# Rank ties and gate parts of the router on VectorE instead of GpSimd, and the side steps of the last two chunks at nearer slots

## The chip, the cores and the metric

The kernel runs on one core of a Trainium2 chip. The metric is the device time of one execution in microseconds. Three runs of the kernel before gave 2157.25 to 2158.16 us, median 2157.73.

## The reference

The input is x, four images of 128 channels by 64 x 64, in float32. Layer 0 is attention over all 4096 positions of an image with a group norm ahead of it and a residual behind it; layer 1 takes the positions as tokens, adds a local attention without softmax, and then a mixture of eight experts of which each token uses two.

```python
# layer 0: full attention over N = 4096 positions of each image
h = group_norm(x, norm_w, norm_b)
q, k, v = h @ Wq + bq, h @ Wk + bk, h @ Wv + bv
attn = softmax(q k^T * C ** -0.5)
x = x + (attn @ v) @ Wo + bo
# layer 1: tokens t, local attention in blocks of 256 with a halo of 255, no softmax
t = tokens(x)
t = t + window_attention(layer_norm(t))
# mixture of experts
n = layer_norm(t)
router_probs = softmax(n @ router_w + router_b)          # 8 experts
top_p, top_i = top_k(router_probs, 2)
top_p = top_p / sum(top_p)
t = t + sum_k top_p[k] * (n @ expert_w[top_i[k]] + expert_b[top_i[k]])
```

## The kernel before

The 16384 queries are taken in 32 chunks of 512 (eight chunks for each image). A chunk has 16 slots: in each, TensorE makes the scores of 128 queries against 1024 keys (`scores`, three products of float16 halves, L958), VectorE takes their extreme (`take_max`, L706), ScalarE the exponential (L461), and five slots later ScalarE and VectorE split the weighted probabilities into a high and a low half (L472, L716), which a DMA turns. Twelve slots after its first scores the value products of the chunk begin (`values`, L976 to L978), 16 of them, one for each slot. They add up in the bank psO, which ScalarE empties at the end of a chunk into zg (`copy_heads`, L479). The next chunk's value products wait for that copy.

Everything behind layer 0's attention is made of side steps. The table SIDE_AT gives each slot a pair (n, j): n a chunk's number, j from 0 to 15. Each engine has a function `side(n, j)` that issues, behind the slot's main work, the steps due in it. A step has a lag and a j: with lag 3 the step of chunk n - 3 is issued in (n, j). The local attention of a chunk has lags 1 and 2, the router and the gate lag 3, the experts lag 4. So in each slot the engines work at one chunk's scores, another's values, and side steps of up to four others. Each engine issues its instructions in this order; between engines only semaphores hold them together.

The gate of a chunk runs so: TensorE makes logits (`router`, L1032, j = 9), VectorE scales them and compares each expert's logit with each other's (`gate_logits`, j = 10; `gate_compare`, L790 for greater and L791 for equal, j = 11). GpSimd breaks ties (`break_ties`, L360 and L363, j = 11): equal logits count for the one of the lower number. VectorE sums the ranks, masks and normalises (`gate_weights`, L797 to L804, j = 12). GpSimd scales the weights and splits them into three bfloat16 parts (`gate_parts`, L371 to L380, j = 13). TensorE turns them (`turn_gates`, L1045, j = 15), ScalarE stores them as gT (`store_gates`, L541). In the expert loop (lag 4, j = 0 to 8) each expert's gate is spread over the partitions by a product with sel (`spread_gate`, L1056), VectorE multiplies it into the tokens (`gate_input`, L814), and TensorE adds the expert's product (`expert`, L1060). `result` (L820) and the store follow at j = 9 and 10.

The logits, the turned gates and the spread gates all go through one PSUM bank, ps2. So the router of a chunk waits until the expert loop of the chunk before is done with it.

The last scores are in slot 517 of 589, the last value products in slot 529. The 60 slots behind them hold side steps only, and are as long as these steps take one after the other.

The functions that the diff touches stand below with their line numbers.

Of the kernel before, what the change touches and what calls it, by code (L numbers as in the profile page):

```python
# [5 lines left out]
def conv_attn_hybrid_kernel(nc, x, norm_w, norm_b, wq, bq, wk, bk, wv, bv_rows, wo, bo,  # L6
# [9 lines left out]
    P = 128  # L16
# [34 lines left out]
    with ctx:  # L51
# [154 lines left out]
        END = side_slot(NALL + 3) + 11  # L206
# [30 lines left out]
        def has(n, lag):  # L237
            return lag <= n < NALL + lag
# [4 lines left out]
        def _(sp):  # L243
# [35 lines left out]
            for slot in range(END):  # L279
                if slot - DELAY in SCORE_AT:  # L280
                    turn(*SCORE_AT[slot - DELAY])
                if slot in LOAD_AT:
                    load_x(*LOAD_AT[slot])
                if slot in SIDE_AT:
                    n, j = SIDE_AT[slot]
                    if j == 10 and has(n, 4):
                        store(n - 4)
                if slot in RESIDUAL_AT:
                    load_residual(RESIDUAL_AT[slot])
# [23 lines left out]
        def _(pool):  # L313
# [44 lines left out]
            def break_ties(m):  # L358
                pool.wait_ge(compared, m + 1)
                nc.gpsimd.tensor_tensor(equal[:, :, :], equal[:, :, :],  # L360
                                        lower[:, :].unsqueeze(1).to_broadcast([P, 4, E * E]), ALU.mult).then_inc(tie_step, 1)
                pool.wait_ge(tie_step, m + 1)
                nc.gpsimd.tensor_tensor(above[:, :, :], above[:, :, :], equal[:, :, :], ALU.add).then_inc(tied, 1)  # L363

            def gate_parts(m):
                pool.wait_ge(weighed, m + 1)
                if m:
                    pool.wait_ge(gates_turned, m)
                part = [gparts[:, :, :].rearrange("p a (r n) -> p a r n", n=GROW)[:, :, :, q * E:(q + 1) * E]
                        for q in range(GPARTS)]  # L370
                nc.gpsimd.tensor_tensor(gt4[:, :, GPARTS, :], gt4[:, :, 0, :],  # L371
                                        rsm[1][:, 3, :].unsqueeze(2).to_broadcast([P, 4, E]), ALU.mult).then_inc(part_step, 1)
                pool.wait_ge(part_step, 4 * m + 1)
                nc.gpsimd.tensor_copy(part[0], gt4[:, :, :, :]).then_inc(part_step, 1)
                pool.wait_ge(part_step, 4 * m + 2)
                nc.gpsimd.tensor_tensor(gr[:, :, :, :], gt4[:, :, :, :], part[0], ALU.subtract).then_inc(part_step, 1)
                pool.wait_ge(part_step, 4 * m + 3)
                nc.gpsimd.tensor_copy(part[1], gr[:, :, :, :]).then_inc(part_step, 1)
                pool.wait_ge(part_step, 4 * m + 4)
                nc.gpsimd.tensor_tensor(part[2], gr[:, :, :, :], part[1], ALU.subtract).then_inc(parted, 1)  # L380

            def side(n, j):
                if has(n, 1):
                    if j == 0:
                        residual(n - 1)
                    if j == 1:
                        ln_mean(0, n - 1)
                    if j == 3:
                        ln_rsqrt(0, n - 1)
                    if j == 9:  # L390
                        mask_edges(n - 1)
                if has(n, 3):
                    if j == 0:
                        ln_mean(1, n - 3)
                    if j == 5:
                        ln_rsqrt(1, n - 3)
# [7 lines left out]
            for slot in range(END):  # L404
# [4 lines left out]
                if slot in SIDE_AT:  # L409
                    side(*SIDE_AT[slot])  # L410

        @block.scalar
        def _(act):
# [105 lines left out]
            def scale_window(m, tiles_added):  # L519
                act.wait_ge(window_added, 2 * tiles_added)  # L520
# [22 lines left out]
            def side(n, j):  # L543
                if has(n, 1):
                    if j == 1:
                        ln_sums(0, n - 1)
                    if j == 2:
                        ln_squares(0, n - 1, y)
                    if j == 5:
                        ln_scale(n - 1)  # L550
                    if j == 6:
                        ln_store(n - 1)
                    if j == 9:
                        l1_query(n - 1)
                if has(n, 2):
                    if j == 12:
                        scale_window(n - 2, min(n, NALL))
                if has(n, 3):
                    if j == 0:
                        ln_sums(1, n - 3)  # L560
                    if j == 3:
                        ln_squares(1, n - 3, waste)
                    if j == 10:
                        exp_logits(n - 3)
                    if j == 15:
                        store_gates(n - 3)
# [3 lines left out]
            for slot in range(END):  # L570
# [19 lines left out]
                if slot in SIDE_AT:  # L590
                    side(*SIDE_AT[slot])

        @block.vector
        def _(dve):
# [167 lines left out]
            def l1_residual(m):  # L762
                dve.wait_ge(attended, m + 1)
                v.tensor_tensor(t1[:, m % 2, :], ps0[:, :], tt[:, m % 2, :], ALU.add).then_inc(t1_ready, 1)
# [9 lines left out]
            def gate_logits(m):  # L774
# [3 lines left out]
                link(v.tensor_tensor(lg[:, :, :], ps2[:, 0:4 * E].rearrange("p (a n) -> p a n", a=4),  # L778
# [28 lines left out]

            def gate_input(m, e):
# [5 lines left out]
                v.tensor_tensor(zg[:, e % 2, :], ps2[:, :], t1[:, m % 2, :], ALU.mult).then_inc(gated, 1)  # L814

            def result(m):
# [3 lines left out]
                v.tensor_tensor(ob[:, :], ps1[:, :], t1[:, m % 2, :], ALU.add).then_inc(result_ready, 1)  # L820

            def side(n, j):
                if has(n, 4):
                    if j < E:
                        gate_input(n - 4, j)
                    if j == 9:
                        result(n - 4)
                if has(n, 1):
                    if j == 3:
                        ln_seed(0, n - 1)  # L830
                    if j in (7, 8):
                        l1_keys_values(n - 1, j - 7)
                    if j in (10, 11):
                        add_windows(n - 1, j - 10)
                if has(n, 3):
                    if j == 5:
                        ln_seed(1, n - 3)
                    if j == 10:
                        gate_logits(n - 3)
                    if j == 11:  # L840
                        gate_compare(n - 3)
                    if j == 12:
                        gate_weights(n - 3)
                if has(n, 2) and j == 13:
                    l1_residual(n - 2)
# [323 lines left out]
```

## Time and profile before

| | |
|---|---|
| median of three runs | 2157.73 us |
| profiled execution | 2158.72 us |
| its span, first to last instruction | 2156.7 us |
| TensorE matmuls busy | 2017.3 us, 94% |
| VectorE busy | 1804.2 us, 84% |
| ScalarE busy | 1598.5 us, 74% |
| GpSimd busy | 584.7 us, 27% |
| mean granted TensorE clock | 0.988 of full speed |

Engines in the rows: PE is TensorE, DVE is VectorE, ACT is ScalarE, POOL is GpSimd, SP is SyncE. A row of the page or of the trace has the line of the kernel, the operation, and what is written from what (`out<-in`, by tile names without their numbers). "idle before" is time in which the engine stood still just before such an instruction, and the arrow names what ended it. A profiled execution is one run, so its numbers are compared with its own time, 2158.72 us.

### The profile page before, as it was taken

The numbers are of one execution on the slowest core, as the hardware profiler recorded it, in microseconds if no ns is written. First come the engines' busy times: TensorE is split into PE (matmuls) and PEld (weight loads), VectorE is DVE, ScalarE is ACT, GpSimd is POOL, SyncE is SP. The second block draws the span as 40 slices with busy tenths as digits, with TensorE's granted clock in tenths as the row PEclk, the third lists the DMA queues.
The fourth block names the chain that finished last, engine by engine and source line by source line (L and its number), as shares of the span: only waits on it lengthen the run. The fifth ranks groups of instructions, "written<-read, shape, count | busy, mean of one in ns | idle before, by whom it ended". The sixth has DMA issues, their size and how long they took to land.

```text
span 2156.7 us, 34939 instructions
## 1 busy us (share of the span) xinstructions
PE 2017.3 (94%) x11815; PEld 1284.1 (60%) x11903; DVE 1804.2 (84%) x3204; ACT 1598.5 (74%) x3122; POOL 584.7 (27%) x1704
## 2 busy tenths in 40 slices
PE   3889999999999999999999999999999999999976
PEld 1455666665666666665666666666566666666642
DVE  4888888898888888888888988889888888888834
ACT  3787887778777777888678887777877777788620
POOL 0011123322223222322223332232222233323332
PEclk9999999999999999999999999999999999999987
DMA  2798887776787778887677888887768877778800
GB/s 68 127 174 159 157 157 147 145 140 126 138 155 146 145 151 149 158 151 136 121 139 150 152 152 156 155 146 136 121 133 148 153 148 141 147 150 145 157 23 15
DMA packets 1083173, 297.47 MB, mean 138 GB/s; under 512 B 1068156, under 2 KB 1070684, under 8 KB 1082996
## 3 DMA queue, kind: packets, MB, share of 16 engines
q1 hardware_dynamic: 1080224, 293.94, 73.1%
q8 instruction: 95, 1.56, 0.3%
q10 hardware_dynamic: 2772, 1.31, 0.3%
q14 instruction: 82, 0.67, 0.1%
HBM read 18.35 MB, written 8.39 MB: 12 GB/s over the span
## 4 chain that ended last, share of the span: by engine, by line
PE 48%; DVE 21%; ACT 16%; issue 9%; POOL 5%; DMA 1%; SPq 0%; DVEq 0%; ACTq 0%; POOLq 0%
PE psS L958 14%; DVE probs L706 9%; PE ps L1060 7%; ACT probs L461 7%; PE psO L976 5%; PE psO L978 5%; PE psO L977 5%; ACT split L472 4%; DVE split L716 4%; PE ps L1014 3%; PE ps L1004 2%; PE ps L1056 2%; ACT y L499 2%; POOL rsm L306 1%; DVE zg L814 1%
## 5 line engine op out<-in xcount | busy, mean ns | idle before, releaser
L461 ACT ACTIVATE probs<-psS,nb,sc 128x1024 f32<-128x1024 f32 x512 | 613.6, 1198 | 252.5 <-DVE probs L706 252.1
L716 DVE SCALAR_TENSOR_TENSOR split<-probs,weight,split 128x1024 f16<-128x1024 f32 x512 | 675.2, 1319 | 91.6 <-ACT split L472 85.9
L706 DVE TENSOR_SCALAR_CACHE_REDUCE probs<-psS,nsc 128x1024 bf16<-128x1024 f32 x512 | 655.2, 1280 | 102.7 <-PE psS L958 94.9
L472 ACT ACTIVATE split<-probs,weight 128x1024 f16<-128x1024 f32 x512 | 586.2, 1145 | 88.3 <-POOL weight L337 87.1
L976 PE MATMUL psO<-turned_p,vh 128*128 128x256 f16 x2048 | 559.7, 273 | 24.1 <-ACT zg L479 24.1
L977 PE MATMUL psO<-turned_p,vh 128*128 128x256 f16 x2048 | 559.2, 273 | 0.0
L978 PE MATMUL psO<-turned_p,vl 128*128 128x256 f16 x2048 | 559.2, 273 | 0.0
L958 PE MATMUL psS<-kh,qh 128*128 128x512 f16 x1024 | 305.8, 380 | 10.2 <-ACT probs L461 7.2
L958 PE MATMUL psS<-kh,ql 128*128 128x512 f16 x1024 | 306.0, 380 | 0.0
L958 PE MATMUL psS<-kl,qh 128*128 128x512 f16 x1024 | 305.9, 380 | 0.0
L1060 PE MATMUL ps<-zg,ew_s 128*128 128x512 f32 x512 | 268.3, 607 | 11.5 <-DVE zg L814 9.0
L976 PEld LDWEIGHTS psO<-turned_p,vh 128*128 128x128 f16 x2048 | 201.1, 98 | 116.7 <-ACT zg L479 37.9
L328 POOL TENSOR_TENSOR prod<-rowsum,rescale 128x4 f32<-128x4 f32 x128 | 31.0, 242 | 877.8 <-ACT probs L461 877.8
L977 PEld LDWEIGHTS psO<-turned_p,vh 128*128 128x128 f16 x2048 | 200.8, 98 | 83.4 <-issue 16.5
L978 PEld LDWEIGHTS psO<-turned_p,vl 128*128 128x128 f16 x2048 | 200.8, 98 | 23.6
L814 DVE TENSOR_TENSOR zg<-ps,t 128x512 f32<-128x512 f32 x256 | 174.4, 681 | 36.7 <-PE ps L1056 35.3
L958 PEld LDWEIGHTS psS<-kh,qh 128*128 128x128 f16 x1024 | 98.2, 98 | 144.0 <-issue 92.9
L958 PEld LDWEIGHTS psS<-kh,ql 128*128 128x128 f16 x1024 | 100.5, 98 | 121.8 <-issue 1.7
L958 PEld LDWEIGHTS psS<-kl,qh 128*128 128x128 f16 x1024 | 100.4, 98 | 121.5 <-issue 1.3
L302 POOL TENSOR_TENSOR rsm<-rsm 128x4 f32<-128x4 f32 x192 | 62.3, 325 | 169.4 <-DVE rsm L296 159.4
L1060 PEld LDWEIGHTS ps<-zg,ew_s 128*128 128x128 f32 x512 | 97.8, 196 | 14.8 <-issue 3.7
L461 ACT ACTIVATION_READ_ACCUMULATOR probs<-psS,nb,sc 128x1 f32 x512 | 98.4, 192 | 0.0
(175 smaller groups left out, 2331.2 us busy)
## 6 DMA issues: line engine op xcount, KB each, us to landing
h<-x_in SPq DMA_DIRECT2D x32, 256.0 KB, 4.2
turned_p<-split SPq DMA_TRANSPOSE x512, 4.3
tt<-x_in SPq DMA_DIRECT2D x32, 256.0 KB, 3.8
out<-ob SPq DMA_DIRECT2D x32, 256.0 KB, 3.1
ew_s<-expert_w ACTq DMA_DIRECT2D x1, 512.0 KB
wkv_s<-l_wkvT ACTq DMA_DIRECT2D x1, 128.0 KB
bkv_s<-l_bkv_rows ACTq DMA_DIRECT2D x1, 128.0 KB
turned_p<-c_sel ACTq DMA_DIRECT2D x1, 96.0 KB
```

The source lines that it names most:

```text
L302: eng.tensor_tensor(s[1], s[3], s[3], ALU.mult).then_inc(step, 1)
L461: nc.scalar.activation(probs[:, k % RP, :], bank("scores", k), ACT.Exp, scale=sc[:, :], bias=nb[:, t % 2, g:g + 1], accum_out=rowsum[:, t ...
L472: nc.scalar.activation(split[:, k % RH, 0, :], probs[:, k % RP, :], ACT.Copy, scale=weight[:, t % 2, g:g + 1]).then_inc(high_split, 1)
L706: v.tensor_scalar(probs[:, k % RP, 0:KG // 2].bitcast(bf16), bank("scores", k), nsc[:, :], None, ALU.mult, ALU.min, accum_out=nb[:, t % 2, ...
L716: v.scalar_tensor_tensor(split[:, k % RH, 1, :], probs[:, k % RP, :], weight[:, t % 2, g:g + 1], split[:, k % RH, 0, :], ALU.mult, ALU.sub ...
L814: v.tensor_tensor(zg[:, e % 2, :], ps2[:, :], t1[:, m % 2, :], ALU.mult).then_inc(gated, 1)
L958: last = mm(dst[:, half * T:(half + 1) * T], q[:, n % 2, query], key[:, at:at + T], start=first, stop=final)
L976: mm(dst, vh[:, kt, :], high, start=(kt == 0), stop=False)
L977: mm(dst, vh[:, kt, :], low, start=False, stop=False)
L978: last = mm(dst, vl[:, kt, :], high, start=False, stop=(kt == KT - 1))
L1014: last = mm(ps0[:, 0:3 * P], k3[:, 2 * i + u, :], v3[:, 2 * i + u, :, :].rearrange("p a n -> p (a n)"), start=(u == 0), stop=(u == 1))
L1060: mm(ps1[:, :], ew_s[:, e, :], zg[:, e % 2, :], start=False, stop=(e == E - 1)).then_inc(expert_done, 1)
```

## The change

Two things change.

`break_ties` and `gate_parts` are the same instructions as before, issued by VectorE instead of GpSimd. Ties come directly behind the comparison in the slot of j = 11; parts come in the slot of j = 13, behind that slot's maximum and split and ahead of `l1_residual`.

The fixed (lag, j) of the side steps become a table STEPS, and a second table CLOSER gives the last two chunks other places. Chunk 30's router, logits, comparison, weights, parts and turn move from j = 9 to 15 of lag 3 to j = 6 to 10. Chunk 31's second attention stage moves from j = 12 to 15 of lag 2 to j = 0 to 2, its router and gate from lag 3 into j = 11 to 15 of lag 2, its expert loop to nine slots behind the start of chunk 30's loop. END, the number of slots, falls by seven. For these two chunks the logits and turned gates go to a bank of the scores (psS) instead of ps2, and chunk 31's tokens are put in h. Some waits are added that these places need; two of them hold in all chunks: `spread_gate` also waits for gates_stored, and `l1_attend` for summed.

```diff
+        STEPS = {"residual": (1, 0), "turn0": (1, 1), "squares0": (1, 2), "norm0": (1, 3), "scale0": (1, 5), "back0": (1, 6),
...
+        CLOSER = {LAST - 1: {"router": (3, 6), "logits": (3, 7), "compare": (3, 8), "weights": (3, 9), "parts": (3, 9),
+                             "gates": (3, 10), "store_gates": (3, 10)},
+                  LAST: {"sums": (2, 0), "attend": (2, 1), "turn1": (2, 2), "sums1": (2, 4), "squares1": (2, 6),
...
+        def t1_of(m):
+            return t1[:, m % 2, :] if m < LAST else h[:, 0:T]
+
+        def gate_bank(m):
+
+            return ps2 if m < LAST - 1 else psS[:, 0, 0:T]
...
-                    if j == 11:
-                        break_ties(n - 3)
-                    if j == 13:
-                        gate_parts(n - 3)
...
             def store_gates(m):
                 act.wait_ge(gates_turned, m + 1)
-                nc.scalar.activation(gT[:, :], ps2[:, 0:T // 2].bitcast(bf16), ACT.Copy).then_inc(gates_stored, 1)
...
+                if m >= LAST - 1:
+                    act.wait_ge(gate_spread, E * m)
+                nc.scalar.activation(gT[:, :], gate_bank(m)[:, 0:T // 2].bitcast(bf16), ACT.Copy).then_inc(gates_stored, 1)
...
+            def break_ties(m):
+                dve.wait_ge(compared, m + 1)
+                v.tensor_tensor(equal[:, :, :], equal[:, :, :],
+                                        lower[:, :].unsqueeze(1).to_broadcast([P, 4, E * E]), ALU.mult).then_inc(tie_step, 1)
+                dve.wait_ge(tie_step, m + 1)
+                v.tensor_tensor(above[:, :, :], above[:, :, :], equal[:, :, :], ALU.add).then_inc(tied, 1)
+
+            def gate_parts(m):
+                dve.wait_ge(weighed, m + 1)
+                if m:
+                    dve.wait_ge(gates_turned, m)
...
+                v.tensor_tensor(gt4[:, :, GPARTS, :], gt4[:, :, 0, :],
+                                        rsm[1][:, 3, :].unsqueeze(2).to_broadcast([P, 4, E]), ALU.mult).then_inc(part_step, 1)
+                dve.wait_ge(part_step, 4 * m + 1)
+                v.tensor_copy(part[0], gt4[:, :, :, :]).then_inc(part_step, 1)
+                dve.wait_ge(part_step, 4 * m + 2)
+                v.tensor_tensor(gr[:, :, :, :], gt4[:, :, :, :], part[0], ALU.subtract).then_inc(part_step, 1)
+                dve.wait_ge(part_step, 4 * m + 3)
+                v.tensor_copy(part[1], gr[:, :, :, :]).then_inc(part_step, 1)
+                dve.wait_ge(part_step, 4 * m + 4)
+                v.tensor_tensor(part[2], gr[:, :, :, :], part[1], ALU.subtract).then_inc(parted, 1)
...
+                if "compare" in due:
+                    gate_compare(due["compare"])
+                    break_ties(due["compare"])
+                if "weights" in due:
+                    gate_weights(due["weights"])
+                if "parts" in due:
+                    gate_parts(due["parts"])
+                if "attend" in due:
+                    l1_residual(due["attend"])
...
             def router(m):
                 pe.wait_ge(t1_ready, m + 1)
                 pe.wait_ge(centred_stored, 3)
-                if m:
+                if m >= LAST - 1:
+                    pe.wait_ge(probs_made, SLOTS * NALL)
+                    pe.wait_ge(gates_stored, m)
+                elif m:
                     pe.wait_ge(gated, E * m)
...
             def spread_gate(m, e):
-                if e:
+                if m or e:
                     pe.wait_ge(gated, E * m + e)
+                pe.wait_ge(gates_stored, m + 1)
                 mm(ps2[:, :], sel[:, e, :], gT[:, :], start=True, stop=True).then_inc(gate_spread, 1)
```

How the change moves instructions shows in the order of each engine. First VectorE in the middle of a chunk, before: the comparison with equal (L791), the next slot's maximum (L706) and split (L716), the rank (L797).

```order
L791 TENSOR_TENSOR y<-lg 128x256
L706 TENSOR_SCALAR probs,nb<-psS,nsc 128x1024
L716 SCALAR_TENSOR_TENSOR split<-probs,weight,split 128x1024
L722 RECIPROCAL inverse<-total 128x1
L797 TENSOR_REDUCE rank<-y 128x32
```

The same place after (L788 is now the comparison, L703 the maximum, L713 the split, L794 the rank):

```order
L788 TENSOR_TENSOR y<-lg 128x256
L807 TENSOR_TENSOR y<-y,lower 128x256
L810 TENSOR_TENSOR y<-y 128x256
L703 TENSOR_SCALAR probs,nb<-psS,nsc 128x1024
L713 SCALAR_TENSOR_TENSOR split<-probs,weight,split 128x1024
```

The two tie steps stand ahead of the next slot's maximum. Two slots on, VectorE before, from the last step of the weights (L804) to the residual (L764):

```order
L804 TENSOR_TENSOR gt<-gt,er 128x4x24
L706 TENSOR_SCALAR probs,nb<-psS,nsc 128x1024
L716 SCALAR_TENSOR_TENSOR split<-probs,weight,split 128x1024
L764 TENSOR_TENSOR t<-ps,tt 128x512
L706 TENSOR_SCALAR probs,nb<-psS,nsc 128x1024
```

And after (L801 is the last step of the weights, L818 to L827 the parts, L761 the residual):

```order
L801 TENSOR_TENSOR gt<-gt,er 128x4x24
L703 TENSOR_SCALAR probs,nb<-psS,nsc 128x1024
L713 SCALAR_TENSOR_TENSOR split<-probs,weight,split 128x1024
L818 TENSOR_TENSOR gt<-gt,rsm 128x4x8
L821 CAST gparts<-gt 128x16x8
L823 TENSOR_TENSOR gr<-gt,gparts 128x128
L825 CAST gparts<-gr 128x16x8
L827 TENSOR_TENSOR gparts<-gr,gparts 128x16x8
L761 TENSOR_TENSOR t<-ps,tt 128x512
L703 TENSOR_SCALAR probs,nb<-psS,nsc 128x1024
```

Five steps stand between the split and the residual, ahead of the next maximum. The third place is TensorE near the end, before: from the last expert products of chunk 29 (L1060) over chunk 30's router (L1032), chunk 31's attend (L1022), the turns (L1045, L986) to chunk 30's expert loop (L1051, L1056).

```order
L1060 MATMUL ps<-zg,ew_s 128x512 x2
L1032 MATMUL ps<-rw_s,t 128x8 x4
L1022 MATMUL ps<-q,mcur 128x256 x2
L1045 MATMUL ps<-identb,gparts 128x128 x4
L986 MATMUL ps<-ident,t 128x128 x4
L1051 MATMUL ps<-gT,eb_s 128x512
L1056 MATMUL ps<-gT,sel 128x512 x2
```

After, the same stretch (L1094 is the expert product, L1063 the router, L1076 the turn of the gates, L1084 the bias and L1090 the spread gate of chunk 30's loop):

```order
L1063 MATMUL psS<-rw_s,t 128x8 x4
L1090 MATMUL ps<-gT,sel 128x512
L1094 MATMUL ps<-zg,ew_s 128x512 x2
L1076 MATMUL psS<-identb,gparts 128x128 x4
L1063 MATMUL psS<-rw_s,h 128x8 x4
L1076 MATMUL psS<-identb,gparts 128x128 x4
L1084 MATMUL ps<-gT,eb_s 128x512
L1090 MATMUL ps<-gT,sel 128x512 x2
```

Chunk 30's router now stands inside chunk 29's loop, and the router and the turned gates of chunk 31 stand ahead of chunk 30's loop; the attend and the turn of chunk 31 moved further forward, into the first rounds of chunk 29's loop.

## Rows read from the trace of the kernel before

**Rows 1.** The page, first part: busy us of each engine (share) xinstructions.

```profile
PE 2017.3 (94%) x11815; PEld 1284.1 (60%) x11903; DVE 1804.2 (84%) x3204; ACT 1598.5 (74%) x3122; POOL 584.7 (27%) x1704
```

**Rows 2.** Who waited for whom, whole run: us in total, times, longest.

```profile
PE psO L976 <- ACT zg L479: 24.1, 28, 1.9
```

**Rows 3.** Chain of waits, 1191 to 1206 us: start, us, what.

```profile
1191.33 0.34 DVE y L791
...
1195.17 0.02 issue
...
1198.81 1.29 DVE probs L706 x2
...
1204.41 0.68 ACT zg L479
```

**Rows 4.** Timeline of that chunk: start, us, engine, line, operation, tiles, shape, [idle before].

```profile
1191.24 0.42 DVE L791 TENSOR_TENSOR y<-lg 128x256 f32<-128x256 f32 x1
...
1191.67 1.28 DVE L706 TENSOR_SCALAR_CACHE_REDUCE probs<-psS,nsc 128x1024 bf16<-128x1024 f32 x1
...
1192.74 0.72 POOL L363 TENSOR_TENSOR y<-y 128x256 f32<-128x256 f32 x1
...
1192.88 1.67 DVE L716 SCALAR_TENSOR_TENSOR split<-probs,weight,split 128x1024 f16<-128x1024 f32 x1
...
1195.38 1.03 PE L1022 MATMUL ps<-q,mcur 128*128 128x256 f32 x4
...
1197.01 1.28 DVE L716 SCALAR_TENSOR_TENSOR split<-probs,weight,split 128x1024 f16<-128x1024 f32 x1
...
1200.12 1.20 ACT L461 ACTIVATE probs<-psS,nb,sc 128x1024 f32<-128x1024 f32 x1 [0.67 <-DVE probs L706]
...
1202.98 0.59 PE L958 MATMUL psS<-kh,qh 128*128 128x512 f16 x2
...
1205.14 0.28 PE L976 MATMUL psO<-turned_p,vh 128*128 128x256 f16 x1 [0.70 <-ACT zg L479]
```

**Rows 5.** VectorE by line: busy us, mean ns of one | idle before.

```profile
L780 DVE TENSOR_TENSOR lg<-lg,rb_s 128x32 f32<-128x32 f32 x32 | 6.2, 192 | 1.1
...
L635 DVE TENSOR_TENSOR turned_p<-turned_p,eb_s 96x128 f32<-96x128 f32 x1 | 0.3, 289 | 0.0
...
L634 DVE CAST eb_s<-turned_p 96x128 bf16<-96x128 f32 x1 | 0.2, 223 | 0.0
```

**Rows 6.** Timeline of the tail, 2106 us to the end.

```profile
2106.70 0.20 POOL L302 TENSOR_TENSOR rsm<-rsm 128x4 f32<-128x4 f32 x1 [8.87 <-DVE rsm L296]
...
2109.75 0.20 POOL L308 TENSOR_TENSOR rsm<-rsm 128x4 f32<-128x4 f32 x1
...
2112.03 0.73 POOL L360 TENSOR_TENSOR y<-y,lower 128x256 f32<-128x256 f32 x1 [2.09 <-DVE y L791]
...
2113.59 0.42 DVE L797 TENSOR_REDUCE rank<-y 128x32 f32<-128x256 f32 x1 [1.64 <-POOL y L363]
...
2115.04 0.24 POOL L371 TENSOR_TENSOR gt<-gt,rsm 128x32 f32<-128x32 f32 x1 [1.48 <-DVE gt L804]
...
2117.06 0.61 PE L1045 MATMUL ps<-identb,gparts 128*128 128x128 bf16 x4 [4.02 <-POOL gparts L380]
...
2118.76 0.63 PE L1056 MATMUL ps<-gT,sel 128*128 128x512 bf16 x1
...
2124.45 0.69 DVE L814 TENSOR_TENSOR zg<-ps,t 128x512 f32<-128x512 f32 x1 [0.80 <-PE ps L1056]
...
2129.16 0.69 DVE L814 TENSOR_TENSOR zg<-ps,t 128x512 f32<-128x512 f32 x1 [0.48 <-PE ps L1056]
...
2140.19 0.63 PE L1056 MATMUL ps<-gT,sel 128*128 128x512 bf16 x1
...
2151.70 0.69 DVE L814 TENSOR_TENSOR zg<-ps,t 128x512 f32<-128x512 f32 x1 [0.48 <-PE ps L1056]
...
2153.61 0.69 DVE L820 TENSOR_TENSOR ob<-ps,t 128x512 f32<-128x512 f32 x1 [1.22 <-PE ps L1060]
```

More of the change, by code:

```diff
@@ L284, in _ @@
                 if slot in SIDE_AT:
-                    n, j = SIDE_AT[slot]
-                    if j == 10 and has(n, 4):
-                        store(n - 4)
+                    due = DUE.get(SIDE_AT[slot], {})
+                    if "store" in due:
+                        store(due["store"])
                 if slot in RESIDUAL_AT:
@@ L819, in result @@
                     dve.wait_ge(stored, 16 * m)
[L820 to L845, printed above, removed]
+                v.tensor_tensor(ob[:, :], ps1[:, :], t1_of(m), ALU.add).then_inc(result_ready, 1)
@@ new lines, in side @@
+            def side(due):
+                for e in range(E):
+                    if f"spread{e}" in due:
+                        gate_input(due[f"spread{e}"], e)
+                if "result" in due:
+                    result(due["result"])
+                if "norm0" in due:
+                    ln_seed(0, due["norm0"])
+                if "pair0" in due:
+                    l1_keys_values(due["pair0"], 0)
+                if "pair1" in due:
+                    l1_keys_values(due["pair1"], 1)
+                if "block0" in due:
+                    add_windows(due["block0"], 0)
+                if "block1" in due:
+                    add_windows(due["block1"], 1)
+                if "norm1" in due:
+                    ln_seed(1, due["norm1"])
+                if "logits" in due:
+                    gate_logits(due["logits"])
+                if "compare" in due:
[7 more added lines that the diff above has]
+                    l1_residual(due["attend"])
@@ L1019, in l1_attend @@
                 pe.wait_ge(window_scaled, m + 1)
+                if m:
+                    pe.wait_ge(summed[1], m)
                 pe.wait_ge(l1_q_stored, m + 1)
@@ new lines, in side @@
+            def side(due):
+                if "bias" in due:
+                    expert_bias(due["bias"])
+                for e in range(E):
+                    if f"spread{e}" in due:
+                        spread_gate(due[f"spread{e}"], e)
+                    if e and f"expert{e - 1}" in due:
+                        expert(due[f"expert{e - 1}"], e - 1)
+                if f"expert{E - 1}" in due:
+                    expert(due[f"expert{E - 1}"], E - 1)
+                if "router" in due:
+                    router(due["router"])
+                if "gates" in due:
+                    turn_gates(due["gates"])
+                if "turn0" in due:
+                    turn_tokens(0, due["turn0"], tt[:, due["turn0"] % 2, :], layer0_out)
+                if "back0" in due:
+                    turn_norm(due["back0"])
+                if "pair0" in due:
+                    l1_keys_values(due["pair0"], 0)
+                if "pair1" in due:
+                    l1_keys_values(due["pair1"], 1)
+                if "queries" in due:
+                    l1_queries(due["queries"])
+                if "block0" in due:
+                    l1_block(due["block0"], 0)
+                if "block1" in due:
+                    l1_block(due["block1"], 1)
+                if "attend" in due:
+                    l1_attend(due["attend"])
+                if "turn1" in due:
+                    turn_tokens(1, due["turn1"], t1_of(due["turn1"]), t1_ready)
```

173 lines of the change are left out of this document (69 added, 104 removed).

## The prediction

> **What bounds the kernel now.** I read the busy line of the page first: TensorE is busy 94% of the span, VectorE 84%, GpSimd 27% [rows 1]. That looks like a kernel with room on VectorE, and the question is whether the room lies where the new instructions go. So next comes what TensorE waits for: its largest repeated wait is the first value product of a chunk (psO, line 976) for ScalarE's copy of the heads (zg, L479), 24.1 us in 28 waits [rows 2]. There are 31 such places (every chunk but the first), so only three do without it. The chain of waits around one of them says what lies behind the copy [rows 3]: comparisons on VectorE (L791), three maxima with the splits and weights between them up to 1198.81, then ScalarE, whose queue ends in the copy at 1204.41. No TensorE piece stands in the chain between 1191.33 and 1205.14. The timeline of the same chunk says that the product starts at 1205.14 after 0.70 us idle behind that copy [rows 4]. In that stretch VectorE is never free: maximum, split, small steps, maximum, split, one behind the other. The mean of 84% is made elsewhere in the chunk.
>
> That is where the change puts its work: the tie steps come right behind L791, the gate parts right behind the split at 1197.01. Both are ahead of the maximum at 1198.81.
>
> **Ties, per chunk.** Off GpSimd: two instructions, hidden, since VectorE does a maximum and a split meanwhile. On VectorE: two of 128x256 like L791 (0.42 us), each waiting for the one before. Between dependent steps the chain has pieces of 0.02 [rows 3], so with what lies around them such steps start 0.45 apart. Today the maximum starts 0.43 behind L791's start (1191.24 to 1191.67); then it starts 0.45 + 0.45 + 0.40 = 1.30 behind it. Cost +0.87. From below 0.7 (pitch 0.34, as the chain has it for L791, if the waits cost nothing), from above 1.0.
>
> **What GpSimd gives back.** The split that runs beside GpSimd's L363 takes 1.67 us, the next one 1.28 [rows 4]. With L363 gone I take 0.38 off. Bounds 0 (another GpSimd step moves in, or the stretch had another cause) and 0.48. The Trainium skill says of this (SBUF, "Who interferes with whom") that a VectorE instruction with two inputs in SBUF and a GpSimd instruction that reads SBUF exclude each other for a whole instruction. The row agrees in kind, with 0.39 us. By the same page the parts on GpSimd should stretch a split too; the split at 1197.01 beside them has its plain 1.28, so I credit nothing for those.
>
> **Parts, per chunk.** Five dependent steps behind the split: one of 128x32 like L780 (0.19), two casts of 128x128 like L634 (0.22), two subtractions like L635 (0.29) [rows 5]; each plus 0.03 to the next, and the last overlaps its follower by some 0.08: 0.22 + 0.25 + 0.32 + 0.25 + 0.21 = 1.25. The casts write blocks of eight elements and may run no faster than the subtractions: +0.14. I take 1.30. Bounds 1.0 and 1.6 (each step as long as the largest). Behind them in VectorE's queue wait the residual L764 (its reader on TensorE stands two slots further on in the plan, later than the shift) and the maximum at 1198.81, for which ScalarE waits already.
>
> **Sum of a chunk:** 0.87 - 0.38 + 1.30 = 1.79 us for the maximum at 1198.81, and by the chain the same for the exponential, the heads' copy and the product. TensorE may stop a little earlier too: the scores at 1202.98 stand 1.66 us behind the end of the exponential that frees their bank (1200.12 + 1.20), which comes 1.79 later; but what it loses there it doesn't wait at 1205.14 again, so the shift is still 1.79. From there to the next chunk's comparison everything follows TensorE, and nothing returns the shift. Bounds of a chunk: 0.7 + 1.0 - 0.48 = 1.2, and 1.0 + 1.6 - 0 = 2.6.
>
> **How many chunks.** The gate of chunk m runs four chunks later in this place, so chunks 4 to 31 pay: 28, less the three with no wait. 25 x 1.79 = 44.8. The three have slack of unknown size; between 0 and 1.8 each I take 0.5: 1.5. Steady part: +46.3.
>
> **The tail.** After the last products it is one chain. Today the expert loops of chunks 30 and 31 start at 2118.76 and 2140.19, and the last result ends at 2154.30 (2153.61 + 0.69) [rows 6]: 21.4 + 14.1 us. From the loop of 29 to that of 30 it is a period of the same kind with a turn and an attend more; I take 22.2. Each gate there goes VectorE, GpSimd, VectorE, GpSimd, TensorE with nobody else at work; L360 to L797 is 1.56 us and becomes 0.87, L371 to L1045 is 2.02 and becomes 1.30: 1.4 saved per chunk. Then the closer steps. Chunk 31's attend, turn and router and chunk 30's router enter the loop of chunk 29, and both gates come ahead of the loop of chunk 30:
> - loop of 29: about 11.5 as today (2140.19 to 2151.70), +3 for attend, turn and router (near 1 each, as L1022), +1 for logits that wait for the inverse root;
> - gate of 30: from the end of the Newton steps (2109.95) to L1045 (2117.06) 7.1, less 1.4, less 0.6 as the logits need no new router: 5.1;
> - chunk 31: seed 0.6 and Newton 3.25 (2106.70 to 2109.95), its gate 5.7, then turn and store (2117.06 to 2118.76) 1.7: 11.3.
> Together 31.9 against 22.2: +9.7. The loops of 30 and 31 then run without a gap: 10.4 to the start of the last gated input (2118.76 to 2129.16), 1.2 to the first of chunk 31, seven rounds of 1.18 (2124.45 to 2129.16 is four), 2.6 from the last (2151.70) to the end, and 0.7 for the result and the store of gates between: 23.2 against 35.5, -12.3. Most of it is that the second loop has no gate in front; the rest that eight rounds of 1.18 are 9.4, where the loop of chunk 31 by itself takes 11.5. With chunk 29's own 1.4: tail = 9.7 - 12.3 - 1.4 = -4. Bounds -10 and +1: the additions in loop 29 may fall into waits of TensorE, or the second loop run no quicker than the one alone.
>
> The waits added on TensorE (gates_stored before each spread, summed before attend) hold nothing back: both were set some slots earlier. Lines 1032 and 1045 of the last two chunks write into the scores' banks, which nobody needs any more by then. The table DUE names the same slots as before for chunks 0 to 29.
>
> **Sum.** 2158.7 (the profiled execution, span 2156.7) + 46.3 - 4 = 2201; the median of the runs lies 1.0 below that execution, so 2200.
>
> **Rivals.**
> - *VectorE has room* (faster). Place: between L791 and the maximum at 1198.81. If VectorE could catch up there before anyone needs its result, the 28 chunks cost 0 and only the tail counts: 2157.7 - 4 = 2154. For it: 84% busy, and TensorE's scores at 1202.98 stand 1.66 us behind the exponential they need. Against: the heads' copy isn't 1.66 late, it is waited for. It decides from the point where the copy's lateness falls under zero, i.e. if the added time per chunk were under 0 net, or the wait at L976 were made by the product before it. The Trainium skill would push the same way (Perfetto Trace Analysis, "Optimizing GPSIMD Operations": prefer other engines to GpSimd where possible); its neighbouring section, "Optimizing Scalar/DVE Operations", says to move work off a saturated VectorE, which is the reading that these rows support.
> - *Half absorbed.* Only the parts or only the ties reach the copy (say TensorE's run ahead grows in the rest of the chunk): about 0.9 a chunk, 25 x 0.9 - 4 = +19: 2176. For it: rows near the three chunks without wait show that slack exists somewhere; against: in the other 25 none stands in the chain.
> - *More than the sum.* Steps on VectorE at the upper bounds, and the stretched split remaining: 2.6 x 25 + 3 x 1.8 - 2 = +68: 2226. For it: casts with a strided output don't occur on VectorE before.
> - *No change*: the shift returns for another reason and the tail gives its upper bound 1: within 0.2%.
>
> **Chances.** Forecast 0.70 (2188 to 2212), more than the sum 0.09, half absorbed 0.11, VectorE has room 0.07, no change 0.03. What three runs can tell from no change is about 0.2%, 4 us. So faster 0.07, same 0.03, slower 0.90. The range takes in the chunk's bounds only partly: from 1.2 x 25 - 8 = +22, 2180, to 2.2 x 25 + 1 = +56, 2214. What is left out is the first rival, part of the second and most of the third.
>
> **What would show it.** In the profile after: VectorE about 70 us busier (2.2 x 32), GpSimd less by more than that, as its steps are longer; TensorE's wait at the first value product for the heads' copy grown from 24 us by up to 45, with a part of it moved to scores and attend; the maximum two places behind the comparison 1.8 us later against its scores; the split in between at 1.28. In the tail: two expert loops back to back, the last with rounds of 1.18 throughout. The prediction is wrong if a chunk's period (L791 to the next chunk's) stays what it is, or if that wait of TensorE doesn't grow; then VectorE wasn't the last to end there.

## The result, and the profile after

The kernel after takes 2232.15 us (median of 4 runs, 2231.02 to 2233.16), the kernel before beside it 2157.94 (4 runs, 2157.25 to 2158.84): a ratio of 1.0346, 95% interval 1.0334 to 1.0359. It is 74 us slower. The forecast was 2200 in a range of 2180 to 2214: the direction is right, the size is 32 us short and outside the range.

The profiled execution took 2233.16 us, its span 2231.2. First the busy line of the page after (busy us of each engine, share, instructions; before in [rows 1]):

```profile
PE 2048.8 (92%) x11816; PEld 1294.4 (58%) x11903; DVE 1856.6 (83%) x3428; ACT 1599.7 (72%) x3122; POOL 461.4 (21%) x1480
```

From its list of waits the row that answers to [rows 2] (total us, times, longest):

```profile
PE psO L1002 <- ACT zg L475: 58.3, 28, 2.2
```

VectorE has 52 us more work, GpSimd 123 less. The wait of the first value product for the heads' copy has grown by 34 us in the same 28 places. And there is a number that shouldn't move: TensorE does the same products, but is busy for 31.5 us more (2017.3 before). Products became slower.

Next the timeline of the chunk that [rows 3] and [rows 4] show for before. VectorE between the comparison (now L788) and the maximum (L703):

```profile
1233.17 0.42 DVE L788 TENSOR_TENSOR y<-lg 128x256 f32<-128x256 f32 x1
...
1233.63 0.42 DVE L807 TENSOR_TENSOR y<-y,lower 128x256 f32<-128x256 f32 x1
...
1234.09 0.42 DVE L810 TENSOR_TENSOR y<-y 128x256 f32<-128x256 f32 x1
...
1234.43 1.28 DVE L703 TENSOR_SCALAR_CACHE_REDUCE probs<-psS,nsc 128x1024 bf16<-128x1024 f32 x1
...
1235.63 1.28 DVE L713 SCALAR_TENSOR_TENSOR split<-probs,weight,split 128x1024 f16<-128x1024 f32 x1
...
1240.57 0.18 DVE L818 TENSOR_TENSOR gt<-gt,rsm 128x32 f32<-128x32 f32 x1
...
1240.79 0.23 DVE L821 CAST gparts<-gt 128x128 bf16<-128x128 f32 x1
...
1241.05 0.29 DVE L823 TENSOR_TENSOR gr<-gt,gparts 128x128 f32<-128x128 f32 x1
...
1241.38 0.23 DVE L825 CAST gparts<-gr 128x128 bf16<-128x128 f32 x1
...
1241.64 0.29 DVE L827 TENSOR_TENSOR gparts<-gr,gparts 128x128 bf16<-128x128 f32 x1
...
1242.45 1.28 DVE L703 TENSOR_SCALAR_CACHE_REDUCE probs<-psS,nsc 128x1024 bf16<-128x1024 f32 x1
...
1248.78 0.28 PE L1002 MATMUL psO<-turned_p,vh 128*128 128x256 f16 x1 [2.19 <-ACT zg L475]
```

The tie steps (L807, L810) stand 0.46 apart behind L788, the maximum 1.26 behind L788 (0.43 before); the split that took 1.67 beside GpSimd's step takes 1.28; the five parts run from 1240.57 to 1241.93. The value product behind waits 2.19 us where it waited 0.70. So far the sum's picture holds, down to tenths.

What the sum lacks is seen one chunk on. The same product, the same wait, from the timeline of TensorE in the next chunk:

```profile
1311.75 0.40 PE L1002 MATMUL psO<-turned_p,vh 128*128 128x256 f16 x1 [2.19 <-ACT zg L475]
1311.94 0.42 PE L1003 MATMUL psO<-turned_p,vh 128*128 128x256 f16 x1
1312.15 0.42 PE L1004 MATMUL psO<-turned_p,vl 128*128 128x256 f16 x1
```

The two behind the value product of 1248.78, in the chunk before:

```profile
1248.90 0.27 PE L1003 MATMUL psO<-turned_p,vh 128*128 128x256 f16 x1
1249.01 0.27 PE L1004 MATMUL psO<-turned_p,vl 128*128 128x256 f16 x1
```

The products start some 0.2 us apart in the one chunk, 0.11 in the other. The windows view of the two stretches behind the two waits, with what each engine was busy and, third from the right, the granted TensorE clock:

```profile
1248.78:1252.20 3.42, 3.37 (x23) 2.31 (x25) 3.00 (x6) 3.42 (x11) 0.64 (x3) 1.00 1.03 219
1311.78:1315.20 3.42, 3.20 (x14) 2.12 (x16) 2.40 (x4) 3.42 (x12) 0.63 (x3) 0.50 1.20 283
```

After the one wait the clock stays at full speed (2.4 GHz) and 23 products of TensorE fall into the stretch, after the other it is at half (1.2 GHz) and there are 14. The lower clock begins 0.03 us after the wait's end here; over the nineteen places it is from 0.1 ahead of it to 1.4 behind it.

**Chunk by chunk.** A period is the time from one chunk's comparison to the next one's; each of the 28 (chunks 4 to 31) is set against the same period before. Two of them, behind 1233.17, in the timeline of after and then of before, where the first begins at 1191.24 [rows 4]:

```profile
1296.14 0.42 DVE L788 TENSOR_TENSOR y<-lg 128x256 f32<-128x256 f32 x1
...
1360.72 0.42 DVE L788 TENSOR_TENSOR y<-lg 128x256 f32<-128x256 f32 x1
```

```profile
1252.51 0.42 DVE L791 TENSOR_TENSOR y<-lg 128x256 f32<-128x256 f32 x1
...
1313.84 0.42 DVE L791 TENSOR_TENSOR y<-lg 128x256 f32<-128x256 f32 x1
```

62.97 for 61.27, and 64.58 for 61.33: the second is the one with the half clock at 1311.78. They fall into two classes. In nine the clock stays full: typically +1.71 us (61.21 to 62.92). In nineteen there is one stretch of 3.41 us at half clock: typically +3.39 (61.20 to 64.58). Together +78.9. Nineteen stretches of 3.41 us are 64.8 us at half clock, and half of that is lost where TensorE is what everything waits for: 32.4. The rest, 46.5, is the shift. The kernel before has no such stretch in these periods. From the last steps 4.7 us come back, so that the account is 46.5 + 32.4 - 4.7 = 74.2, as measured.

### The profile page after: what moved, and what is told of

Read it like the earlier page. It is cut to its first block, busy times and chain, and to the rows that moved or that the text cites. A ratio compares the mean times of both kernels' runs of the same rounds, so it can differ in the third digit from the quotient of the medians.

```text
span 2231.2 us, 35200 instructions
## 1 busy us (share of the span) xinstructions
PE 2048.8 (92%) x11816; PEld 1294.4 (58%) x11903; DVE 1856.6 (83%) x3428; ACT 1599.7 (72%) x3122; POOL 461.4 (21%) x1480
## 4 chain that ended last, share of the span: by engine, by line
PE 47%; DVE 22%; ACT 14%; issue 10%; POOL 4%; DMA 1%; SPq 0%; DVEq 0%; ACTq 0%; POOLq 0%
PE psS L984 14%; DVE probs L703 7%; PE ps L1094 6%; ACT probs L457 6%; PE psO L1002 5%; PE psO L1004 5%; PE psO L1003 5%; DVE split L713 5%; ACT split L468 3%; PE ps L1040 3%; PE ps L1030 2%; PE ps L1090 2%; ACT y L495 2%; POOL rsm L332 1%; DVE zg L835 1%
## 5 line engine op out<-in xcount | busy, mean ns | idle before, releaser
L703 DVE TENSOR_SCALAR_CACHE_REDUCE probs<-psS,nsc 128x1024 bf16<-128x1024 f32 x512 | 655.2, 1280 | 128.9 <-PE psS L984 121.4
L713 DVE SCALAR_TENSOR_TENSOR split<-probs,weight,split 128x1024 f16<-128x1024 f32 x512 | 664.0, 1297 | 87.1 <-ACT split L468 83.4
L1002 PE MATMUL psO<-turned_p,vh 128*128 128x256 f16 x2048 | 564.4, 276 | 58.3 <-ACT zg L475 58.3
L1004 PE MATMUL psO<-turned_p,vl 128*128 128x256 f16 x2048 | 565.6, 276 | 0.0
L984 PE MATMUL psS<-kh,qh 128*128 128x512 f16 x1024 | 313.2, 388 | 13.0 <-ACT probs L457 9.9
L1094 PE MATMUL ps<-zg,ew_s 128*128 128x512 f32 x512 | 264.9, 600 | 11.1 <-DVE zg L835 9.0
L835 DVE TENSOR_TENSOR zg<-ps,t 128x512 f32<-128x512 f32 x248 | 169.2, 682 | 25.7 <-PE ps L1090 24.3
L1094 PEld LDWEIGHTS ps<-zg,ew_s 128*128 128x128 f32 x512 | 96.4, 193 | 11.8 <-DVE zg L835 2.3
```

What stands on the lines that cost most here:

```text
L703: v.tensor_scalar(probs[:, k % RP, 0:KG // 2].bitcast(bf16), bank("scores", k), nsc[:, :], None, ALU.mult, ALU.min, accum_out=nb[:, t % 2, ...
L713: v.scalar_tensor_tensor(split[:, k % RH, 1, :], probs[:, k % RP, :], weight[:, t % 2, g:g + 1], split[:, k % RH, 0, :], ALU.mult, ALU.sub ...
L835: v.tensor_tensor(zg[:, e % 2, :], ps2[:, :], t1_of(m), ALU.mult).then_inc(gated, 1)
L984: last = mm(dst[:, half * T:(half + 1) * T], q[:, n % 2, query], key[:, at:at + T], start=first, stop=final)
L1002: mm(dst, vh[:, kt, :], high, start=(kt == 0), stop=False)
L1004: last = mm(dst, vl[:, kt, :], high, start=False, stop=(kt == KT - 1))
```

## The experiments

The theory after the result: the shift of VectorE's queue is what was forecast; what came on top is TensorE's clock, which falls behind the longer wait. The rivals: that the added waits or the nearer slots cost something, that only the sum of the VectorE work was too low, or that the heads' copy needn't wait for the exponential ahead of it. Ratios are to the kernel before, with their 95% intervals, and "half clock" counts the stretches in the 28 periods.

**The nearer slots without the move.** The kernel after, with ties and parts back on GpSimd; the added waits stay. The cuts of code here and below are shortened, and the remarks behind # are added.

```diff
-                    break_ties(due["compare"])        # vector
-                if "parts" in due:
-                    gate_parts(due["parts"])          # vector
+                if "compare" in due:                  # gpsimd
+                    break_ties(due["compare"])
+                if "parts" in due:
+                    gate_parts(due["parts"])
```

> The changed kernel with ties and parts back on GpSimd; the closer slots and all added waits stay. Theory (the steady part of the loss is VectorE's delay of the heads' copy plus the lower granted clock behind the longer wait of TensorE): nothing of it is left, 2157 us, since the closer slots gain what the two GpSimd gates on the chain of the tail cost more. Rival (the added waits of every spread and of the attend cost TensorE time in all chunks): still 20 to 30 us over before, about 2185.

Measured: 2158.93 us, ratio 1.0009 (0.9999 to 1.0018). The 28 periods together differ by 0.02 us from those before, and the wait is the old one:

```profile
PE psO L1003 <- ACT zg L503: 24.1, 28, 1.9
```

So neither the added waits nor the table cost anything in the long part, and the nearer slots alone win nothing at the end (2157 had been expected).

**The move without the nearer slots.** The kernel before, with both functions on VectorE, the parts at their old place (j = 13).

```diff
                         gate_compare(n - 3)
+                        break_ties(n - 3)         # vector, no longer gpsimd
...
+                    if j == 13:
+                        gate_parts(n - 3)         # vector, no longer gpsimd
```

> The kernel before with ties and parts on VectorE and nothing else. Theory: 28 chunks x 1.68 = 47, the clock about 32, less 4 for three shorter gates in the tail: 2157.7 + 75 = 2233. Rival (a part of the loss comes with the closer slots or the added waits): 2201.

Measured: 2229.72 us, ratio 1.0347 (1.0331 to 1.0362). The 28 periods +77.2, 18 of them with half clock. The whole loss is here.

```profile
PE psO L975 <- ACT zg L451: 58.3, 28, 2.2
```

**Ties alone and parts alone.** The kernel before with the first hunk of that diff, then with the second.

> The kernel before with the two tie steps alone on VectorE. Theory: 0.87 - 0.40 = 0.47 a chunk, 28 x 0.47 = 13, less 2 in the tail, and no fall of the clock, as TensorE's wait for the heads' copy grows only from 0.7 to 1.2 us: 2169. Rival (the clock falls with any longer wait): 19 x 1.7 = 32 more, 2200. Rival (ties cost nothing, the loss is the parts): 2156.

Measured: 2167.15 us, ratio 1.0051 (1.0036 to 1.0066). The periods +14.6 together, typically +0.43 each; no half clock.

> The kernel before with the five steps of the parts alone on VectorE. Theory: 1.2 a chunk, 28 x 1.2 = 34, less 2 in the tail, and the clock between 0 and 32 us, as the wait grows to 1.9 us, near that of both together (2.2): 2190 to 2222. Rival (only both together hurt, each alone is absorbed): 2157.

Measured: 2207.65 us, ratio 1.0239 (1.0222 to 1.0257). The periods +53.5 with 12 at half clock (40.9 us, so 20.5 of the loss); net of that typically +1.28 each. The waits of the two, ties first:

```profile
PE psO L975 <- ACT zg L470: 27.5, 28, 1.9
```

```profile
PE psO L976 <- ACT zg L460: 55.2, 28, 2.7
```

Net of the clock the two are worth 0.43 and 1.28, 1.71 together, which is the clean period of the kernel after. They add up; the clock doesn't: none for the ties, 20 us for the parts, 32 for both. Nor does the longest wait bring it for sure: with the parts alone the 25 waits of 1.84 us and more include one of 2.69 us with no half clock behind it and one of 2.70 us with it.

**More work for TensorE.** This is the test of the clock. Ahead of the scores that stand before a chunk's first value product the kernel after gets eight more products; the scores overwrite them.

```diff
+                if n and i == PV_START:
+                    for copy in range(8):
+                        mm(dst[:, ...], qh[:, n % 2, query], kh[:, ...], start=True, stop=True)
                 for q, key, first, final in (...):
```

> The changed kernel, where TensorE makes eight products of 128x512 more (1.7 us, float16, overwritten by the scores that follow) ahead of the scores in front of each chunk's first value product. Theory (the idle time ahead of the product lets the granted clock fall, and 32 us of the loss are that): the wait of 2.2 us shrinks to 0.5, the clock stays up, and although TensorE does 31 x 1.7 us more, the kernel gets faster: about 2232 - 32 = 2200. Rival (the low stretches come from something else): TensorE's wait only changes its name, 2232; or the added work shifts the scores too, 2232 to 2260.

Measured: 2208.89 us, ratio 1.0233 (1.0216 to 1.025): 23 us faster than the kernel after, with more work. The timeline shows the added products (L983) and the value product behind them:

```profile
1232.59 1.90 PE L983 MATMUL psS<-kh,qh 128*128 128x512 f16 x8
...
1236.25 0.28 PE L1006 MATMUL psO<-turned_p,vh 128*128 128x256 f16 x1 [0.47 <-ACT zg L475]
```

The whole run's wait at that place:

```profile
PE psO L1006 <- ACT zg L475: 11.5, 26, 0.5
```

The product starts no earlier against VectorE, but the engine worked instead of waiting: 0.47 us are left of 2.19. No period has half clock, and together they cost +51.4 (1.84 each), where the kernel after has 78.9. The shift stays, the clock term is gone. The time is 9 us above the 2200 that were expected: net of the clock the spare products cost 4.9 in the 28 periods (51.4 against 46.5), most of it around the three chunks without a wait, and 3.2 ahead of the first (its comparison starts at 299.25, in the kernel after at 296.01).

**The same products in the kernel before**, as a control: there the wait is short and nothing can be won.

> The kernel before with the same eight spare products (1.7 us, overwritten by the scores behind them) ahead of each chunk's first value product. It is the control for the filled kernel after. Theory (the products fill a wait of TensorE; where the wait is shorter than they are, the rest is added): the wait is 0.7 to 0.9 us a chunk here, so up to 31 x 0.9 = 28 us may be added, but the chip's clock is no gain here, since hardly any stretch of these periods is at half clock: 2165 to 2190, the wait at the first value product near 0. Rival (spare products themselves raise the speed of the rest, whatever the wait): at or under 2157.

Measured: 2180.66 us, ratio 1.011 (1.0095 to 1.0126). The 28 periods +22.2, typically 0.83: 1.7 us of products less what had been waited. Of the 28 waits at the value product (L980) one is left, in chunk 1:

```profile
PE psO L980 <- ACT zg L479: 0.2, 1, 0.2
```

Spare products cost time where the clock isn't at stake; in the kernel after they win 23.

**Heads' copy first.** In ScalarE's slot the copy is issued ahead of the split and the exponential, so that it needn't follow VectorE's late maximum. On the kernel after:

```diff
+                if slot in HEADS_AT:
+                    copy_heads(HEADS_AT[slot])
                 if slot - DELAY in SCORE_AT:
                     split_high(*SCORE_AT[slot - DELAY])
...
-                if slot in HEADS_AT:
-                    copy_heads(HEADS_AT[slot])
```

> The changed kernel with ScalarE's copy of the heads ahead of the split and the exponential of its slot instead of behind them. Theory (the copy is late only because it stands behind an exponential that waits for VectorE): TensorE's wait at the first value product falls to some 0.1 us, the clock stays up, and since VectorE has free time later in the chunk its delay is absorbed: 2130 to 2160. Rival (VectorE's delay reaches TensorE by another way, over the bank of the scores or the next splits): 2190 or more.

Measured: 2196.86 us, ratio 1.0181 (1.0166 to 1.0196). The wait for the heads is gone, and another stands there:

```profile
PE ps L1084 <- DVE ql L687: 32.3, 21, 1.6
```

```profile
1231.89 0.74 DVE L687 SCALAR_TENSOR_TENSOR ql<-ps,cols,qh 128x512 f16<-128x512 f32 x1
...
1232.79 0.38 PE L1084 MATMUL ps<-gT,eb_s 128*128 128x512 bf16 x1 [1.57 <-DVE ql L687]
```

VectorE's queue now reaches TensorE by the low half of the queries (`query_low`), for which the experts' bias waits. The hope that the shift would be absorbed fell; the rival, that VectorE's lateness finds the next way, held. But the new wait is shorter (at most 1.6) and half clock comes in 2 periods only. The 28 periods cost +40.5 together, 38 less than in the kernel after, 29 of it from the 17 stretches that are gone.

**The same with the gate on GpSimd**, with the nearer slots and on the kernel before. Can the old 24 us of wait be had?

> Gate on GpSimd, closer slots, and the heads' copy ahead of the split. Theory: the 0.7 us wait of 28 chunks goes, 2158 - 20 = 2138. Rival (the exponential behind the copy comes 0.8 us later and TensorE waits for its bank instead): 2158 to 2170.

> The kernel before with the heads' copy alone ahead of the split. Theory: 2157.7 - 20 = 2138; rival as above, 2158 to 2170. Beside the run with the closer slots it tells what these are worth once the gate is on GpSimd: theory 0 to 1 us.

Measured: 2163.8 us, ratio 1.0031 (1.0021 to 1.0041), and 2165.75 us, ratio 1.0034 (1.0021 to 1.0047). No: each is slower, by 4.9 us in the 28 periods. The waits, of the first and the second kernel:

```profile
PE ps L1085 <- DVE ql L715: 14.9, 21, 0.7
```

```profile
PE ps L1051 <- DVE ql L690: 14.9, 21, 0.7
```

It looks as if 24.1 us of wait had become 14.9, but the wait only moved. Three more rows of the second kernel:

```profile
PE ps L1056 <- DVE zg L814: 14.7, 24, 1.8
PE psS L942 <- ACT probs L461: 12.1, 10, 1.8
PE ps L1051 <- ACT gT L541: 5.2, 6, 1.3
```

In the kernel before they are 8.3, 8.2 and 0.7: with the heads' copy 41.3 us there, 46.9 here. The copy, 0.76 us of ScalarE's time each chunk, now stands ahead of a split and an exponential. And 4.0 of the 4.9 us stand in the three periods (8, 16, 24) where nobody had waited for it, 1.26 to 1.48 each; in the other 25 together it is 0.9. So where the copy wasn't late the move only costs, and where it was another wait takes its place. That the copy's 0.76 us do it was not tried by itself.

**VectorE for the last three gates only.** The nearer slots as in the first experiment; ties and parts on VectorE where the chunk is 29, 30 or 31.

```diff
+                    if due["compare"] >= LAST - 2:
+                        break_ties(due["compare"])    # vector
...
+                if "parts" in due and due["parts"] >= LAST - 2:
+                    gate_parts(due["parts"])          # vector
```

> The closer steps kept, ties and parts on VectorE only in the gates of chunks 29, 30 and 31 (which stand at or behind the last maxima), on GpSimd for all others. Theory (the shift of the 28 chunks is caused by the VectorE work ahead of the maximum, and the tail is worth what the kernel after shows, -4.6 us): 28 chunk periods as before, each within 0.1 us; TensorE's wait at the first value product 24 us; three gates shorter by about 1.4 each, so about 4 us less than the closer steps with the gate on GpSimd: 2153 to 2155, a ratio to the kernel before of 0.998 to 0.9985. Rival (the tail's gain of the kernel after comes from its state at the end of the long part, not from the engine of its gates): no difference to the closer steps with GpSimd, 2157 to 2160, ratio 1.0 to 1.001.

Measured: 2153.96 us (11 runs), ratio 0.9985 (0.9976 to 0.9993): the one version that beats both kernels, by 3.3 us over before and 78 over after. All 28 periods are as before within 0.02 us, and the wait is the old one:

```profile
PE psO L1031 <- ACT zg L503: 24.0, 28, 1.9
```

In the profiled execution the last result starts at 2148.70 where it started at 2153.61 [rows 6]:

```profile
2148.70 0.69 DVE L869 TENSOR_TENSOR ob<-ps,h 128x512 f32<-128x512 f32 x1 [1.22 <-PE ps L1123]
```

Slots alone gave nothing (2158.93), both together 5.0 us less than that. Three gates at the estimated 1.4 would be 4.2.

## Why the prediction was right in its direction and wrong in its size

- **What bounds the kernel: right.** The row that was named, the first value product behind the heads' copy, is the one that grew, from 24.1 to 58.3 us; the loss stands in the 28 chunks, and "VectorE has room" (2154) fell with the first two experiments.
- **Ties, +0.87: right.** The maximum stands 1.26 behind the comparison instead of 0.43, +0.83. **The split, -0.38: right.** 1.67 became 1.28. Alone, both together cost 0.43 where 0.49 was said. By the Trainium skill (SBUF, "Who interferes with whom") GpSimd reading SBUF shuts out a VectorE instruction with two inputs there; the stretch of 0.39 is gone with the step. What the prediction says of the parts is half the story: the split at 1197.01 stands first there and keeps its 1.28, but GpSimd's second cast behind it is long. In the kernel before, in that chunk and in the tail:

```profile
1197.14 1.30 POOL L378 CAST gparts<-gr 128x128 bf16<-128x128 f32 x1
```

```profile
2116.21 0.29 POOL L378 CAST gparts<-gr 128x128 bf16<-128x128 f32 x1
```

1.29 or 1.30 in all 28 chunks with a split beside it, 0.29 in the last four, where VectorE does nothing beside it. To credit nothing on VectorE's side was right; the time went on GpSimd, where nobody waited for it.
- **Parts, +1.30: right.** 1.28 by the experiment. The casts measure 0.23, not the higher bound.
- **Shift of a chunk, 1.79: near.** 1.71 in the clean periods.
- **Number of chunks: wrong in a detail that cancels.** The three chunks without a wait were charged 0.5; their periods (8, 16, 24) cost 1.65, so they had next to no slack. In the periods ahead of them, where a wait of 1.2 to 1.4 us stood before, it is 1.1 to 1.3 instead of 1.7. The steady part net of the clock is 46.5 against a forecast of 46.3.
- **Tail, -4: near.** From the start of chunk 29's expert loop to that of chunk 30's: 22.2 before, 29.8 after, +7.6 for a forecast of +9.7. From there to the end: 35.5 before, 24.4 after, -11.2 for -12.3. Chunk 29's own gate: -1.1 for -1.4. Sum -4.7. The two loops do run back to back, but the second isn't at rounds of 1.18 from its start: its first two gated inputs start 2.12 and 2.06 us behind the one before, the other six 1.18 (forecast 1.2, then seven of 1.18). The rows of after, timeline: the loops of chunks 29 and 30 start, and the last result, which ends at 2228.74:

```profile
2174.61 0.63 PE L1090 MATMUL ps<-gT,sel 128*128 128x512 bf16 x1 [0.22 <-issue]
...
2204.38 0.63 PE L1090 MATMUL ps<-gT,sel 128*128 128x512 bf16 x1 [0.22 <-issue]
...
2228.05 0.69 DVE L841 TENSOR_TENSOR ob<-ps,h 128x512 f32<-128x512 f32 x1 [1.22 <-PE ps L1094]
```

- **"From there to the next chunk's comparison everything follows TensorE, and nothing returns the shift": this is the step that failed.** The prediction takes TensorE's speed as given and passes the delay on one for one. In 19 of 28 chunks the longer wait itself lowered the granted clock for the next 3.41 us and cost another 1.7: a term of +32, missing in the sum and in its bounds. It is the whole miss: 2200 + 32 = 2232. The rows that would have led there were at hand. Chunk 1 of the kernel before has a long wait at this very product; timeline and windows view of before:

```profile
136.16 0.28 PE L976 MATMUL psO<-turned_p,vh 128*128 128x256 f16 x1 [1.95 <-ACT zg L479]
```

```profile
137.07:140.48 3.41, 3.41 (x13) 1.52 (x11) 1.36 (x2) 2.41 (x4) 1.43 (x2) 0.50 1.03 228
1205.14:1208.55 3.41, 3.36 (x23) 2.30 (x25) 2.98 (x6) 3.41 (x11) 0.61 (x3) 1.00 1.09 211
```

Behind 1.95 us the clock is at 0.50, behind the 0.70 of [rows 4] at 1.00. 0.70 and the forecast 1.79 are more than 1.95, in each of 25 places: one row is no proof, but it was enough for a term with a bound. Neither the page's line of clock tenths (nines through the long part, before and after) nor the mean over the span (0.988 and 0.976) makes one look. A rule of the Trainium skill bears on the price (TensorE: Matmul & The Clock Gate, "HAM oscillation — how this bites in real kernels": what the throttle costs is its duration times one minus 1.2/2.4). By it the 64.8 us give an estimate of 32.4, and the two classes of periods agree, 3.39 - 1.71 = 1.68 for one stretch of 3.41.
- **The rival "more than the sum", 2226, came nearest in time and was wrong in cause.** VectorE's steps lie at the taken values, not at their upper bounds. A right-looking number from that rival would have been an accident.
- **What would show it.** TensorE's wait by up to 45 more: 34. GpSimd less by more than VectorE gains: 123 and 52; the 70 us forecast for VectorE left out what the shorter split saves. TensorE busy for longer was not on the list, and was the sign.

```profile
L1002 PE MATMUL psO<-turned_p,vh 128*128 128x256 f16 x2048 | 564.4, 276 | 58.3 <-ACT zg L475 58.3
```

```profile
L1006 PE MATMUL psO<-turned_p,vh 128*128 128x256 f16 x2048 | 559.7, 273 | 11.5 <-ACT zg L475 11.5
```

The first row is from the groups by line of the kernel after, the second from the kernel with the eight more products: 2048 value products of this line each, 276 and 273 ns. Of the 2048 of the kernel after some 2000 last 0.27 to 0.28 us and some 40 last 0.38 to 0.42, so that the mean hardly moves. A mean over a whole run doesn't show a clock; the windows do.

**What stays open.** In the kernel after 25 of the periods have this wait at 2.12 us or more. 19 are followed by half clock, 6 are not, and the waits of the two kinds don't differ in length (2.12 to 2.21 and 2.12 to 2.19). They differ in when they come, but no run moved such a wait in time and kept its length, so what decides between them stays open.

## What to carry to other kernels

An engine with 16% of its time free has no room at a place where it is never free; before moving work there, look at the stretch ahead of the wait that sets the pace. If a change lengthens a wait of TensorE, add a term for its clock, with two prices: none, and half of the stretch that follows, for each place. Where an engine swap helps a chain with nobody else at work and hurts the steady part, split it by stage: here the last three gates on VectorE and the rest on GpSimd took 2153.96 us.

## What the runs showed of the hardware

- The granted clock fell to half behind a wait of 2.1 to 2.2 us once in a chunk of some 63 us, in 19 of 25 places, and stayed there for 3.41 us. With the parts alone on VectorE (waits of 1.84 to 2.70 us) it did in 12 of 25. Behind the same wait of 0.6 to 1.6 us (27 places of the kernel before) it never did. In chunk 1 it did behind 1.95 us in the kernel before and didn't behind 1.93 us in the kernel after.
- Filling that wait with 1.7 us of products whose result is thrown away made the kernel 23 us faster (2232.15 to 2208.89); the same products in the kernel before, whose clock was not in danger, cost 23 us (2157.28 to 2180.66).
- On VectorE a dependent step of 128x256 elements follows the one before 0.46 us after its start (0.42 us long); the same step on GpSimd took 0.73. The second cast of the parts to bfloat16, 128x128, took 0.23 us on VectorE (groups by line of the kernel after, below). On GpSimd it took 0.29 with nothing beside it and 1.30 where it started 0.13 us behind a VectorE split: the mean over the 32, 1.17, is neither.

```profile
L825 DVE CAST gparts<-gr 128x128 bf16<-128x128 f32 x32 | 7.3, 227 | 1.1
```
